# Causal self-attention in a decoder layer: one mask product per score unit, and a second pass over the tokens that reloads the split transposed rows

## The chip, the core and the metric

One core of one Trainium2 chip runs the whole program. The metric is the device time of one execution in microseconds (us); the median of the runs shown is 3043.39 us (3 runs, 3041.3 to 3044.64).

## What is computed

The reference is a decoder layer in float32 on 16 sequences of 256 tokens with 512 features: self-attention, cross-attention and a mixture of experts, each added to its input. Only the first part is changed:

```python
xn = (x - mean(x)) / sqrt(var(x) + 1e-5)
q, k, v = xn @ w_q, *split(xn @ w_kv)          # 16 query heads of 128, 4 groups of keys and values
s = where(row >= column, q @ k.T / sqrt(128), -inf)
x = x + (softmax(s) @ v) @ w_dense
```

Every float32 factor is split into a high and a low part, and a product is three matmuls: high by high, high by low, low by high.

## The kernel before

The function attention_phase works on pairs of sequences (512 tokens, 8 pairs) and on halves of the heads (8 query heads, 2 groups). It goes through all pairs twice, once for each half of the heads, since the split weights of one half fill the room there is: 16 pair steps, numbered 0 to 15 here. Steps 0 to 6 and 9 to 14 are loops over one body; step 7 ("turn") and step 8 ("fresh") also load and split the second half's weights, and step 15 ("last") prepares no further step.

The engines follow orders written out by hand and meet at counting semaphores. The order of a step is a loop over 16 units u, one head of one sequence each:

- TensorE (from L631): `scores` (L558) makes a unit's scores in one bank, ps_s: for the first 128 query rows three 128-column products and a mask matmul (L570: the identity as weights, the triangle `causal` as the moving data, added to the diagonal block), for the second 128 rows three 256-column products and a mask matmul. Then comes half of a query projection (`q_fill`, in units 0 to 11), in odd units from 3 on the product of probabilities and values (`values_product`, L589) of two earlier units, and `transposes` (L580) of the unit before: three 128 x 128 transposes of its probabilities into ps_pT. I call those three T(u). Units 12 to 15 have a quarter of the output product (`dense`) in place of the query projection. After the units come the next step's key, value and first query projections.
- VectorE and ScalarE make the softmax of a unit as a chain: row maxima (L399, L400), two exponentials with their sums on ScalarE (L289, L291), the reciprocal (L407), the scaling of the first block on VectorE (L409) and of the other two on GpSimd (L255); then T(u) on TensorE, and its high and low copies (L284, `pT_low_part` L412). Between these, in the same order, stand the splits of queries and contexts.
- For the step that follows, VectorE takes the statistics of x_in (L361, units 3 to 6) and writes the normalised rows xn (L371, units 9 to 12); TensorE transposes them in units 14 and 15 (`xT_fill` L520: 8 transposes in each, into ps_proj), and ScalarE and VectorE split the result into xT, high and low (XT_STEPS L51, L331, L374).
- SyncE issues the transfers: in every step the next x_in (1 MB), the residual rows acc (1 MB), and at the end the store of acc (L206 to L223).

The rows normalised in steps 8 to 15 are the same 8 pairs as in steps 0 to 7.

Of the kernel before, what the change touches and what calls it, by code (L numbers as in the profile page):

```python
# [20 lines left out]
P = 128  # L21
# [10 lines left out]
    eng.wait_ge(sem, value)  # L32


def attention_phase(nc, x_rows, w_q, w_kv, w_dense, x1_rows, TOKENS, HIDDEN, SEQ, HEADS, GROUPS):


    D = P
# [15 lines left out]
    with ExitStack() as ctx:  # L54
# [55 lines left out]
        veps_done = sem("veps_done")  # L110
        rstd_done = sem("rstd_done")
        xn_done = sem("xn_done")
        proj_filled = sem("proj_filled")
        proj_high = sem("proj_high")
        proj_low = sem("proj_low")
# [23 lines left out]
        def heads_context(c, n):  # L139

            m, b = unit(2 * n)
            return c[:, m // HPG, m % HPG:m % HPG + 2, b * SEQ:(b + 1) * SEQ]

        def tokens(rows, pair):
            return rows[pair].rearrange("(n p) h -> p n h", p=P)
# [45 lines left out]
        with nc.Block() as block:  # L191
            @block.sync
            def _(sp):
                sp.sem_inc(stored, 16)

                def load_weights(half, which):
                    for n in which:
                        _high, _low, raw, src = chunks(half)[n]
                        sp.dma_start(raw, src).then_inc(w_loaded[n], 16)

                sp.dma_start(x_in[:], tokens(x_rows, 0)).then_inc(x_loaded, 16)
                load_weights(0, KV)
                load_weights(0, QUERY)
                load_weights(0, DENSE)

                def body(t, kind, half):  # L206
                    if kind != "last":
                        wait_alone(sp, xn_done, TB * (t + 1), (consts, 6))
                        nxt = 0 if kind == "turn" else t + 1 - half * PAIRS
                        sp.dma_start(x_in[:], tokens(x_rows, nxt)).then_inc(x_loaded, 16)  # L210
                    if kind == "fresh":
                        load_weights(1, DENSE)
                    if kind == "turn":
                        sp.wait_ge(proj_filled, FILLS * t + KT + G + 2)
                        load_weights(1, KV)
                    wait_alone(sp, stored, 16 * (t + 1), (consts, 6))
                    rows = x_rows if half == 0 else x1_rows
                    sp.dma_start(acc[:], tokens(rows, t - half * PAIRS)).then_inc(acc_loaded, 16)
                    if kind == "turn":
                        sp.wait_ge(proj_filled, FILLS * (t + 1))  # L220
                        load_weights(1, QUERY)
                    wait_alone(sp, d_added, G * TB * (t + 1) + 1, (consts, 6))
                    sp.dma_start(tokens(x1_rows, t - half * PAIRS), acc[:]).then_inc(stored, 16)  # L223

                pairs(body)(sp)
                sp.wait_ge(stored, 16 * (HALVES * PAIRS + 1))

            @block.gpsimd
            def _(pool):
                nc.gpsimd.memset(ident[:], 0.0).then_inc(consts, 1)  # L230
                nc.gpsimd.memset(causal[:], 0.0).then_inc(consts, 1)
                nc.gpsimd.memset(minus_half[:], -0.5).then_inc(consts, 1)
                pool.wait_ge(consts, 3)
                nc.gpsimd.affine_select(out=ident[:], in_=ident[:], compare_op=ALU.not_equal, fill=1.0, base=0,
                                        pattern=[[-1, P]], channel_multiplier=1).then_inc(consts, 1)

                nc.gpsimd.affine_select(out=causal[:], in_=causal[:], compare_op=ALU.is_ge, fill=NEG, base=0,
                                        pattern=[[-1, P]], channel_multiplier=1).then_inc(consts, 1)
                pool.wait_ge(consts, 5)
                nc.gpsimd.tensor_copy(ident_b[:], ident[:]).then_inc(consts, 1)  # L240

                def norm_scale(t):

                    wait_alone(pool, aggr_done, TB * (t + 1), (consts, 6))
                    nc.gpsimd.tensor_scalar(veps[:], mv[:, :, 1], LN_EPS, None, ALU.add).then_inc(veps_done, 1)
                    pool.wait_ge(veps_done, t + 1)
                    nc.gpsimd.tensor_tensor(veps[:], veps[:], minus_half[:], ALU.pow).then_inc(rstd_done, 1)

                norm_scale(0)

                def body(t, kind, half):
                    for u in range(UNITS):
                        s = u % 2
                        wait_alone(pool, rinv_done, UNITS * t + u + 1, (consts, 6))
                        nc.gpsimd.tensor_scalar(probs[:, s, P:3 * P], probs[:, s, P:3 * P], rinv[:, s, 1:2], None,  # L255
                                                ALU.mult).then_inc(probs_done, 1)
                        if u == TB + 3 and kind != "last":
                            norm_scale(t + 1)

                pairs(body)(pool)  # L260

            @block.scalar
            def _(act):
# [53 lines left out]
                def body(t, kind, half):  # L317
                    last = kind == "last"
                    for u in range(UNITS):
                        if u:  # L320
                            exponentials(t, u)
                        if u % 2 and (u + 3) // 2 < NH:
                            query(t, (u + 3) // 2)
                        if u % 2 == 1 and u >= 3:
                            context(t, (u - 3) // 2)
                        if u >= 1:
                            probs_transposed(t, u - 1)
                        if u in XT_STEPS and not last:
                            for j in range(*XT_STEPS[u]):
                                act.wait_ge(proj_filled, FILLS * (t + 1) + j + 1)  # L330
                                nc.scalar.activation(xT[0][:, j, :], ps_proj[j % 2][:], ACT.Copy).then_inc(proj_high, 1)  # L331
                        if kind == "turn" and u in SPLIT_AT_TURN[0]:
                            weights_high(1, SPLIT_AT_TURN[0][u])
                        if kind == "fresh" and u in SPLIT_AT_FRESH[0]:
                            weights_high(1, SPLIT_AT_FRESH[0][u])
# [18 lines left out]
            def _(dve):  # L354
# [98 lines left out]
                def body(t, kind, half):  # L453
                    last = kind == "last"
                    for u in range(UNITS):
                        if u:
                            maxima(t, u)
                        if not last:

                            if 3 <= u < 3 + TB:  # L460
                                row_stats(t + 1, u - 3)
                            if u == TB + 3:
                                mean_and_variance(t + 1)
                            if TB + 5 <= u < 2 * TB + 5:
                                apply_norm(t + 1, u - TB - 5)
# [5 lines left out]
                            c_low_part(t, (u - 3) // 2)  # L471
                        if u >= 1:
                            pT_low_part(t, u - 1)
                        if not last:
                            if u in XT_STEPS:
                                xT_low(t + 1, *XT_STEPS[u])
                        if kind == "turn" and u in SPLIT_AT_TURN[1]:
                            weights_low(1, SPLIT_AT_TURN[1][u])
                        if kind == "fresh" and u in SPLIT_AT_FRESH[1]:
# [27 lines left out]
            def _(pe):  # L507
# [50 lines left out]
                def scores(t, u):  # L558

                    m, b = unit(u)  # L560
                    g, s = m // HPG, u % 2
                    if b == 0:
                        pe.wait_ge(proj_low, FILLS * t + 8 + m + 1)
                    for qb in range(2):
                        c0, n = qb * P, (qb + 1) * P
                        q0 = b * SEQ + qb * P
                        product3(ps_s[s][:, c0:c0 + n], qT, (slice(None), m % 4, slice(q0, q0 + P)),
                                 kT, (slice(None), g, slice(b * SEQ, b * SEQ + n)), True, False)

                        ins = nc.tensor.matmul(ps_s[s][:, c0 + n - P:c0 + n], ident_b[:], causal[:], start=False, stop=True)  # L570
                    ins.then_inc(s_filled, 1)

                def first_scores(t):

# [56 lines left out]
                def body(t, kind, half):  # L631
                    last = kind == "last"
                    for u in range(UNITS):
# [6 lines left out]
                            values_product(t, (u - 3) // 2)  # L640
                        if u >= 1:
                            transposes(t, u - 1)
                        if u in XT_STEPS and not last:
                            xT_fill(t + 1, *XT_STEPS[u])
                        if u == UNITS - 4:
                            pe.wait_ge(w_low, NCH * (half + 1))
                        if UNITS - 4 <= u:
# [1 line left out]
                    transposes(t, UNITS - 1)  # L649
                    if kind == "turn":  # L650
                        pe.wait_ge(w_low, NCH + KV[-1] + 1)
                    if not last:
                        k_fill(t + 1, 0)
                    if not last:
# [1645 lines left out]
def decoder_layer(nc, x, context, mask, mask_cols, a_wq, a_wkv, a_wd, x_wq, x_bq, x_wk, x_bk, x_wv, x_bv,  # L2300
# [9 lines left out]
    def by_512(t):  # L2310
        return t.rearrange("(g b) s h -> g (b s) h", b=BANK // S)

    attention_phase(nc, by_512(x), a_wq, a_wkv, a_wd, by_512(x1), B * S, H, S, HEADS, GROUPS)
    cross_attention_phase(nc, x1, context, mask, mask_cols, x_wq, x_bq, x_wk, x_bk, x_wv, x_bv, aux, rinv, x2)
    experts_phase(nc, out, f_wg, f_w13, f_w2, f_bias, *experts_scratch(nc))

# [43 lines left out]
```

## Time and profile before

| | |
|---|---|
| median of the runs shown | 3043.39 us |
| the profiled execution: its own time, its span | 3046.28 us, 3044.8 us |
| self-attention, within the span | 0 to about 1385 us |
| TensorE busy, whole span | 2656.2 us (87%) |
| VectorE, ScalarE, GpSimd busy, whole span | 1936.9, 1354.3, 1041.6 us |
| granted TensorE clock, mean | 0.944 |

Busy times of TensorE overlap, since matmuls are pipelined and their ends are modelled. What one matmul costs is read from the distance between starts.

### The profile page before, as it was taken

The numbers are of one execution on the slowest core, as the hardware profiler recorded it, in microseconds if no ns is written. First come the engines' busy times: TensorE is split into PE (matmuls) and PEld (weight loads), VectorE is DVE, ScalarE is ACT, GpSimd is POOL, SyncE is SP. The second block draws the span as 40 slices with busy tenths as digits, with TensorE's granted clock in tenths as the row PEclk, the third lists the DMA queues.
The fourth block names the chain that finished last, engine by engine and source line by source line (L and its number), as shares of the span: only waits on it lengthen the run. The fifth ranks groups of instructions, "written<-read, shape, count | busy, mean of one in ns | idle before, by whom it ended". The sixth has DMA issues, their size and how long they took to land. (4 is left out here: it accounts for less than half of the span.)

```text
span 3044.8 us, 49987 instructions
## 1 busy us (share of the span) xinstructions
PE 2656.2 (87%) x15042; PEld 1824.1 (60%) x15043; DVE 1936.9 (64%) x3971; ACT 1354.3 (44%) x2725; POOL 1041.6 (34%) x1209
## 2 busy tenths in 40 slices
PE   7999999999999999994788888988888533299997
PEld 6888888888888888882333333333333122166665
DVE  6555566656555566653788888888888368444443
ACT  4333344444333344431476667667767422122221
POOL 2111122221111122211355556556546346423322
PEclk9999999999999999996799999999999866599999
DMA  3111011122110011102767677677777364455554
GB/s 111 42 41 41 1 41 41 41 83 70 42 42 31 10 41 41 41 28 58 133 116 134 123 132 130 127 137 137 132 133 121 60 222 162 160 100 98 103 102 78
DMA packets 140496, 265.50 MB, mean 87 GB/s; under 512 B 39168, under 2 KB 42112, under 8 KB 138896
## 3 DMA queue, kind: packets, MB, share of 16 engines
q1 hardware_dynamic: 111712, 195.58, 28.9%
q0 software_dynamic: 24496, 60.72, 9.6%
q10 hardware_dynamic: 4224, 8.39, 0.7%
q8 instruction: 34, 0.56, 0.1%
q14 instruction: 30, 0.25, 0.0%
HBM read 139.43 MB, written 64.90 MB: 67 GB/s over the span
## 5 line engine op out<-in xcount | busy, mean ns | idle before, releaser
L1397 DVE TENSOR_REDUCE b_negmax<-b_ps_s 128x2 f32<-128x1024 f32 x512 | 616.6, 1221 | 121.6 <-PE b_ps_s L1533 117.4
L1272 ACT ACTIVATE b_probs<-b_ps_s 128x1024 f32<-128x1024 f32 x512 | 517.1, 1022 | 258.8 <-PE b_ps_s L1544 258.0
L255 POOL TENSOR_SCALAR probs<-probs,rinv 128x256 f32<-128x256 f32 x256 | 242.6, 948 | 1099.2 <-DVE rinv L407 1099.2
L289 ACT ACTIVATE probs<-ps_s,negmax 128x128 f32<-128x128 f32 x256 | 94.2, 368 | 480.8 <-DVE negmax L400 480.8
L1544 PE MATMUL b_ps_s<-b_stack 56*128 56x512 f32 x1024 | 253.5, 493 | 50.4 <-DVE b_negmax L1397 33.6
L1544 PEld LDWEIGHTS b_ps_s<-b_stack 56*128 56x128 f32 x1024 | 97.2, 187 | 333.2 <-issue 181.1
L1533 PE MATMUL b_ps_s<-b_stack 54*128 54x512 f32 x1024 | 230.0, 446 | 67.7 <-ACT b_probs L1272 49.7
L1555 PE MATMUL b_ps_o<-b_probs,b_v_stack 128*32 128x512 f32 x2048 | 282.6, 625 | 5.9 <-ACT b_probs L1272 5.9
L511 PE MATMUL ps_proj<-xT_h,wq_h 128*128 128x512 f32 x512 | 215.7, 421 | 0.0
L2150 POOL DMA_INDIRECT out<-e_y,e_place_int x71 | 110.8, 1561 | 276.4 <-DVE e_y L2213 147.0
L511 PE MATMUL ps_proj<-xT_h,wq_l 128*128 128x512 f32 x512 | 201.2, 393 | 0.0
L511 PE MATMUL ps_proj<-xT_l,wq_h 128*128 128x512 f32 x512 | 200.0, 391 | 0.0
L1533 PEld LDWEIGHTS b_ps_s<-b_stack 54*128 54x128 f32 x1024 | 101.8, 195 | 126.1 <-ACT b_probs L1272 78.6
L1155 POOL TENSOR_TENSOR b_out_tiles<-b_o_sb,b_out_tiles 128x512 f32<-128x512 f32 x64 | 82.5, 1290 | 258.1 <-DMA b_out_tiles<-row_sum_inverses 258.0
L511 PE MATMUL ps_s<-kT_h,qT_h 128*128 128x128 f32 (+1 forms) x512 | 164.3, 321 | 0.0
L511 PE MATMUL ps_d<-wd_h,cT_h 128*128 128x512 f32 x384 | 158.1, 412 | 1.4 <-DVE cT_l L356 1.4
L407 DVE RECIPROCAL rinv<-rowsum 128x2 f32<-128x2 f32 x256 | 42.3, 165 | 178.9 <-ACT probs L291 178.9
L2287 PE MATMUL e_ps_h<-c_w_h,e_xT_l 128*128 x284 | 152.1, 536 | 0.0
L511 PE MATMUL ps_d<-wd_h,cT_l 128*128 128x512 f32 x384 | 151.2, 394 | 0.0
L511 PE MATMUL ps_d<-wd_l,cT_h 128*128 128x512 f32 x384 | 150.6, 392 | 0.0
L511 PE MATMUL ps_s<-kT_l,qT_h 128*128 128x128 f32 (+1 forms) x512 | 142.4, 278 | 0.0
L356 DVE TENSOR_TENSOR pT_l<-ps_pT,pT_h 128x384 fp32r<-128x384 f32 x256 | 140.6, 549 | 2.6 <-ACT pT_h L284 2.6
(278 smaller groups left out, 6757.3 us busy)
## 6 DMA issues: line engine op xcount, KB each, us to landing
b_stack<-b_split SPq DMA_DIRECT2D x240, 128.0 KB
e_row<-rows_by_expert SPq DMA_DIRECT2D x71, 258.0 KB, 3.2
x_in<-in_x SPq DMA_DIRECT2D x16, 1024.0 KB, 7.5
x<-acc SPq DMA_DIRECT2D x16, 1024.0 KB, 5.1
b_out_tiles<-row_sum_inverses SPq DMA_DIRECT2D x64, 256.0 KB
b_stack<-b_late SPq DMA_DIRECT2D x96, 128.0 KB
acc<-in_x SPq DMA_DIRECT2D x8, 1024.0 KB, 5.8
acc<-x SPq DMA_DIRECT2D x8, 1024.0 KB, 5.8
```

The lines of the kernel that those rows point to most:

```text
L255: nc.gpsimd.tensor_scalar(probs[:, s, P:3 * P], probs[:, s, P:3 * P], rinv[:, s, 1:2], None, ALU.mult).then_inc(probs_done, 1)
L289: nc.scalar.activation(probs[:, s, 0:P], ps_s[s][:, 0:P], ACT.Exp, bias=negmax[:, s, 0:1], accum_out=rowsum[:, s, 0:1])
L356: return nc.vector.tensor_tensor(dst, ps, h.bitcast(F32), ALU.subtract)
L511: ins = nc.tensor.matmul(out, w[a][w_at], m[b][m_at], start=st, stop=en)
L1155: nc.gpsimd.tensor_tensor(r_b[:, q, :], o_sb[:, q, :], r_b[:, q, :], ALU.mult).then_inc(o_scaled, 1)
L1272: nc.scalar.activation(probs[:, k % 2, p, :, :], ps[:], ACT.Exp, scale=0.25).then_inc(e_done, 1)
L1397: nc.vector.tensor_reduce(negmax[:, k, p, :], ps[:], AX.X, ALU.max, negate=True).then_inc(m_reduced, 1)
L1533: ins = nc.tensor.matmul(ps[:, i, :], stack[rows, quad, 0, p, k * P:(k + 1) * P], stack[rows, quad, 1, p, :], start=True, stop=True)
L1544: ins = nc.tensor.matmul(ps[:, i, :], stack[rows, q, 1, p, k * P:(k + 1) * P], stack[rows, q, 0, p, :], start=True, stop=True)
L1555: ins = nc.tensor.matmul(ps_o[32 * h:32 * h + 32, :], v_stack[:, k, HQ * q + h, :], probs[:, k % 2, h // 2, h % 2, :], start=(k == 0), sto ...
L2150: nc.gpsimd.indirect_dma_start(out, bass.IndirectOffsetOnAxis(place_int[i][:], 0), y[i][:], None, compute_op=ALU.add).then_inc(y_out[i], 16)
L2287: ins = nc.tensor.matmul(ps_h[i][:], xT[a][:, i, j, :], w13[c][:, bass.ds(e, 1), j, :].rearrange("p o f -> p (o f)"), start=(m == 0), stop ...
```

## The change

A unit's mask is added once, after all six products: the triangle is read twice (a stride of zero) and added to the two diagonal blocks in one matmul of 256 columns. The first product of the unit alone opens the accumulation in the bank.

In steps 0 to 7 the two parts of xT (1 MB each) are stored to a new buffer in DRAM. In steps 7 to 14, `given` is true: statistics, normalisation, transposes and splits for the next step are left out, the load of x_in too, and two 1 MB loads bring xT back once the last query projection of the step has read the old one. The semaphore counts that those operations raised (16 per step) are raised by hand in unit 15.

```diff
+        def given(kind, half):
+            return kind == "turn" or half == 1 and kind != "last"
+        def made(kind, half):
+            return kind == "plain" and half == 0
@@ SyncE @@
                 def body(t, kind, half):
-                    if kind != "last":
+                    if kind == "plain" and half == 0:
                         wait_alone(sp, xn_done, TB * (t + 1), (consts, 6))
-                        nxt = 0 if kind == "turn" else t + 1 - half * PAIRS
-                        sp.dma_start(x_in[:], tokens(x_rows, nxt)).then_inc(x_loaded, 16)
+                        sp.dma_start(x_in[:], tokens(x_rows, t + 1)).then_inc(x_loaded, 16)
+                    if half == 0:
+                        wait_alone(sp, proj_low, FILLS * t + KT, (consts, 6))
+                        for i in range(2):
+                            sp.dma_start(xT_pairs[t, i], xT[i][:].bitcast(F32)).then_inc(xT_stored, 16)
...
                     if kind == "turn":
-                        sp.wait_ge(proj_filled, FILLS * (t + 1))
+                        sp.wait_ge(xT_stored, 32 * PAIRS)
+                    if given(kind, half):
+                        wait_alone(sp, proj_filled, FILLS * (t + 1), (consts, 6))
+                        for i in range(2):
+                            sp.dma_start(xT[i][:].bitcast(F32), xT_pairs[t + 1 - PAIRS, i]).then_inc(xT_loaded, 16)
+                    if kind == "turn":
                         load_weights(1, QUERY)
@@ ScalarE @@
-                        if u in XT_STEPS and not last:
+                        if u == UNITS - 1 and given(kind, half):
+                            act.wait_ge(proj_filled, FILLS * (t + 1) + KT)
+                            act.sem_inc(proj_high, KT)
+                        if u in XT_STEPS and made(kind, half):
+                            if u == UNITS - 2:
+                                act.wait_ge(xT_stored, 32 * (t + 1))
@@ VectorE: statistics and norm, then the counts @@
-                        if not last:
+                        if made(kind, half):
...
+                        if u == UNITS - 1 and given(kind, half):
+                            dve.wait_ge(proj_high, FILLS * (t + 1) + KT)
+                            dve.sem_inc(proj_low, KT)
...
-                                 kT, (slice(None), g, slice(b * SEQ, b * SEQ + n)), True, False)
-
-                        ins = nc.tensor.matmul(ps_s[s][:, c0 + n - P:c0 + n], ident_b[:], causal[:], start=False, stop=True)
-                    ins.then_inc(s_filled, 1)
+                                 kT, (slice(None), g, slice(b * SEQ, b * SEQ + n)), qb == 0, False)
+
+                    diagonal = ps_s[s][:].rearrange("p (c k) -> p c k", c=BANK // P)[:, 0:3:2, :]
+                    nc.tensor.matmul(diagonal, ident_b[:], causal[:, None, :].to_broadcast([P, 2, P]),
+                                     start=False, stop=True).then_inc(s_filled, 1)
@@ TensorE @@
-                        if u in XT_STEPS and not last:
+                        if u in XT_STEPS and made(kind, half):
                             xT_fill(t + 1, *XT_STEPS[u])
+                        if u == UNITS - 1 and given(kind, half):
+                            pe.wait_ge(proj_low, FILLS * (t + 1))
+                            pe.sem_inc(proj_filled, KT)
...
+                    if given(kind, half):
+                        pe.wait_ge(xT_loaded, 32 * (t + 2 - PAIRS))
                     if not last:
                         k_fill(t + 1, 0)
```

How TensorE's rows move, in the loop of steps 9 to 14 at unit 14 (scores, T(13), the transposes of xn, the first dense product). Before:

```order
L511 MATMUL ps_s<-kT_h,qT_l 128x128
L570 MATMUL ps_s<-causal,ident_b 128x128
L511 MATMUL ps_s<-kT_h,qT_h 128x256
L511 MATMUL ps_s<-kT_l,qT_h 128x256
L511 MATMUL ps_s<-kT_h,qT_l 128x256
L570 MATMUL ps_s<-causal,ident_b 128x128
L586 MATMUL ps_pT<-ident,probs 128x128 x3
L522 ISA
L518 ISA
L526 MATMUL ps_proj<-ident,xn 128x128 x8
L610 REGISTER_ALU
L511 MATMUL ps_d<-wd_h,cT_h 128x512
```

With the change:

```order
L538 MATMUL ps_s<-kT_h,qT_l 128x128
L538 MATMUL ps_s<-kT_h,qT_h 128x256
L538 MATMUL ps_s<-kT_l,qT_h 128x256
L538 MATMUL ps_s<-kT_h,qT_l 128x256
L598 MATMUL ps_s<-causal,ident_b 128x2x128
L614 MATMUL ps_pT<-ident,probs 128x128 x3
L638 REGISTER_ALU
L538 MATMUL ps_d<-wd_h,cT_h 128x512
```

One mask matmul of the unit is gone and the other has twice the columns; T(13) is followed by the dense product at once. In the loop of steps 0 to 6 the eight transposes stay.

SyncE's transfers in the loop of steps 0 to 6, before:

```order
L210 DMA x_in<-in_x 128x4x512
L30 REGISTER_ALU
L218 ISA
L218 DMA acc<-in_x 128x4x512
L30 ISA
L223 DMA x<-acc 128x4x512
```

With the change:

```order
L219 DMA x_in<-in_x 128x4x512
L30 ISA
L223 ISA
L223 DMA normalised_x_split<-xT_h 128x2048
L223 ISA
L223 DMA normalised_x_split<-xT_l 128x2048
L30 REGISTER_ALU
L231 ISA
L231 DMA acc<-in_x 128x4x512
```

The two stores stand right behind the load of x_in, and the load of acc behind them. In steps 7 to 14 two loads of xT stand between the load and the store of acc, in step 7 also ahead of the query weights.

## Rows read from the trace of the kernel before

**Rows 1.** Windows: us, busy us (count) by engine, granted clock, DMA share, GB/s
```profile
500.00:1000.00 500.00, 494.35 (x2920) 427.84 (x2918) 294.26 (x712) 200.03 (x597) 91.62 (x101) 1.00 0.14 49
1400.00:2300.00 900.00, 756.98 (x4540) 317.20 (x4542) 726.26 (x862) 583.16 (x690) 484.17 (x646) 0.93 0.70 127
```

**Rows 2.** Timeline of TensorE, step 11, unit 15: start, duration, line, out<-moving,weights
```profile
1030.10 0.27 PE L511 MATMUL ps_s<-kT_h,qT_l 128*128 128x128 f32 x1
1030.22 0.23 PE L570 MATMUL ps_s<-causal,ident_b 128*128 128x128 bf16 x1
1030.26 0.36 PE L511 MATMUL ps_s<-kT_h,qT_h 128*128 128x256 f32 x1
1030.46 0.28 PE L511 MATMUL ps_s<-kT_l,qT_h 128*128 128x256 f32 x1
1030.58 0.28 PE L511 MATMUL ps_s<-kT_h,qT_l 128*128 128x256 f32 x1
1030.70 0.23 PE L570 MATMUL ps_s<-causal,ident_b 128*128 128x128 bf16 x1
...
1031.06 0.39 PE L511 MATMUL ps_c<-pT_l,v_h 128*128 128x512 f32 x1
```

**Rows 3.** Timeline of TensorE, step 11: scores(1), T(8), T(10), T(11), next keys
```profile
982.50 0.23 PE L570 MATMUL ps_s<-causal,ident_b 128*128 128x128 bf16 x1
...
1009.24 0.49 PE L586 MATMUL ps_pT<-ident,probs 128*128 128x128 f32 x3
...
1015.49 0.49 PE L586 MATMUL ps_pT<-ident,probs 128*128 128x128 f32 x3
...
1016.99 0.52 PE L586 MATMUL ps_pT<-ident,probs 128*128 128x128 f32 x3 [0.17 <-POOL probs L255]
...
1036.08 0.48 PE L511 MATMUL ps_proj<-xT_h,wkv_h 128*128 128x512 f32 x1
```

**Rows 4.** Timeline of VectorE, step 12: reciprocals of units 8 and 10
```profile
1091.81 0.17 DVE L407 RECIPROCAL rinv<-rowsum 128x2 f32<-128x2 f32 x1 [0.98 <-ACT probs L291]
...
1098.03 0.17 DVE L407 RECIPROCAL rinv<-rowsum 128x2 f32<-128x2 f32 x1 [0.53 <-ACT probs L291]
```

**Rows 5.** Timeline of TensorE, step 15: end of scores(1), and T(11)
```profile
1322.88 0.23 PE L570 MATMUL ps_s<-causal,ident_b 128*128 128x128 bf16 x1
...
1356.80 0.50 PE L586 MATMUL ps_pT<-ident,probs 128*128 128x128 f32 x3
```

**Rows 6.** Timeline of TensorE: T(13) and T(15) in step 14, then in step 15
```profile
1281.02 0.50 PE L586 MATMUL ps_pT<-ident,probs 128*128 128x128 f32 x3
...
1290.88 0.49 PE L586 MATMUL ps_pT<-ident,probs 128*128 128x128 f32 x3
...
1365.75 0.50 PE L586 MATMUL ps_pT<-ident,probs 128*128 128x128 f32 x3
...
1373.89 0.49 PE L586 MATMUL ps_pT<-ident,probs 128*128 128x128 f32 x3
```

**Rows 7.** Timeline of SyncE's queue: stores of acc that end steps 5, 6, 8 and 14
```profile
550.05 0.40 SPq L223 DMA_DIRECT2D x<-acc  x1
634.80 0.40 SPq L223 DMA_DIRECT2D x<-acc  x1
...
811.59 0.39 SPq L223 DMA_DIRECT2D x<-acc  x1
...
1321.80 0.40 SPq L223 DMA_DIRECT2D x<-acc  x1
```

**Rows 8.** Waits: who waited for whom, us in total, times, longest
```profile
DVE stats L361 <- DMA x_in<-in_x: 18.2, 15, 6.6
```

**Rows 9.** Tile x_in, step 12 alone: no load queued behind it for 4 us
```profile
DMA to landing us min/median/max: 7.4/7.4/7.4
```

**Rows 10.** Tile x_in, step 8 alone: two 1 MB weight loads queued right behind it
```profile
DMA to landing us min/median/max: 7.6/7.6/7.6
```

**Rows 11.** Tile wq_raw, step 7: two 1 MB loads issued together
```profile
DMA to landing us min/median/max: 6.1/7.2/8.2
```

More of the change, by code:

```diff
@@ L32, in wait_alone, with attention_phase @@
     eng.wait_ge(sem, value)
-def attention_phase(nc, x_rows, w_q, w_kv, w_dense, x1_rows, TOKENS, HIDDEN, SEQ, HEADS, GROUPS):
+def attention_phase(nc, x_rows, w_q, w_kv, w_dense, xT_pairs, x1_rows, TOKENS, HIDDEN, SEQ, HEADS, GROUPS):
     D = P
@@ L112, in attention_phase @@
         xn_done = sem("xn_done")
+        xT_stored = sem("xT_stored")
+        xT_loaded = sem("xT_loaded")
         proj_filled = sem("proj_filled")
@@ L256, in body @@
                                                 ALU.mult).then_inc(probs_done, 1)
-                        if u == TB + 3 and kind != "last":
+                        if u == TB + 3 and made(kind, half):
                             norm_scale(t + 1)
@@ L473, in body @@
                             pT_low_part(t, u - 1)
-                        if not last:
-                            if u in XT_STEPS:
-                                xT_low(t + 1, *XT_STEPS[u])
+                        if made(kind, half) and u in XT_STEPS:
+                            if u == UNITS - 2:
+                                dve.wait_ge(xT_stored, 32 * (t + 1))
+                            xT_low(t + 1, *XT_STEPS[u])
+                        if u == UNITS - 1 and given(kind, half):
+                            dve.wait_ge(proj_high, FILLS * (t + 1) + KT)
+                            dve.sem_inc(proj_low, KT)
                         if kind == "turn" and u in SPLIT_AT_TURN[1]:
@@ L2311, in by_512 @@
         return t.rearrange("(g b) s h -> g (b s) h", b=BANK // S)
-    attention_phase(nc, by_512(x), a_wq, a_wkv, a_wd, by_512(x1), B * S, H, S, HEADS, GROUPS)
+    xT_pairs = nc.dram_tensor("normalised_x_split", [B * S // BANK, 2, P, H // P, BANK], F32, kind="Internal").ap()
+    attention_phase(nc, by_512(x), a_wq, a_wkv, a_wd, xT_pairs, by_512(x1), B * S, H, S, HEADS, GROUPS)
     cross_attention_phase(nc, x1, context, mask, mask_cols, x_wq, x_bq, x_wk, x_bk, x_wv, x_bv, aux, rinv, x2)
```

## The prediction

> **What bounds the kernel now.** I read the windows first: from 500 to 1000 us TensorE is busy for 494.35 of 500 us at a granted clock of 1.00 (the 2.4 GHz level), while VectorE has 294.26 us [rows 1]. By that table self-attention is bound by TensorE, and every matmul taken out would be a gain. The timelines, read second, show that this holds for only a part of each step. T(11), the transposes of unit 11, starts in step 11 with a wait for GpSimd's scaled probabilities [rows 3]. From the mask that ends scores(1) to T(11) it is 1016.99 - 982.50 = 34.49 us there, and in step 15, where nothing is normalised, 1356.80 - 1322.88 = 33.92 us [rows 3, 5]. Inside this stretch TensorE takes 1015.49 - 1009.24 = 6.25 us for two units [rows 3]. VectorE's loop over two units takes 1098.03 - 1091.81 = 6.22 us, and the only thing that it waits for in it is ScalarE's exponentials (0.98 us, or 0.53 us where a row of xn is written inside that wait) [rows 4]. So the two run in step, and the softmax chain is only 0.03 us per two units faster than TensorE. I therefore split a step in two: the **chain stretch**, from scores(1) to T(11), where TensorE can gain no more than the chain allows, and the **dense stretch**, from T(11) through the dense products, the next keys, values and queries to the next scores(1), where TensorE alone sets the pace.
>
> **The masks.** In unit 15 of step 11 products of 128 and of 256 columns start at the same distance: 1030.22 - 1030.10 = 0.12 us before the first mask, 1030.58 - 1030.46 = 0.12 us between 256-column products [rows 2]. From the last 128-column product to the second 256-column one it is 1030.46 - 1030.10 = 0.36 us, three such slots, so the first mask costs a slot of 0.12 us although it streams only 128 columns [rows 2]. From the second mask to the second product behind it, 0.36 us passes, of which a 512-column product takes most; no more than about 0.12 us is the mask's [rows 2]. The change removes one slot per unit. The other mask streams 256 columns, which fit a slot as the products show. Its price is not in the trace: nothing at the least, another 0.12 us at the most. I take nothing, since doubling the columns costs the products nothing.
>
> In the dense stretch lie scores 13, 14, 15 and the next step's 0 and 1: 5 units in 16 steps, 80 x 0.12 = **9.6 us gained** (bounds 0 and 9.6).
>
> In the chain stretch lie scores 2 to 12, 176 in all. There TensorE needs 33.92 - 11 x 0.12 = 32.6 us of its own, but the chain's loop stays at 6.22 us. What TensorE saves it then waits at T(11), or before the products of probabilities and values. The gain is 0.03 us for each of 5.5 loops, 0.16 us per step, in the 8 steps where neither a late x_in nor a weight split holds the chain (0 and 9 to 15): **1.3 us gained** (bounds 0 and 176 x 0.12 = 21.1).
>
> The chain starts when the mask of scores(1) ends. With twice the columns that may be up to a slot later; I take half, 16 x 0.06 = **1.0 us lost** (0 to 1.9).
>
> **The second pass.** T(13) to T(15) takes 1290.88 - 1281.02 = 9.86 us in step 14, where 16 transposes of xn lie between, and 1373.89 - 1365.75 = 8.14 us in step 15, which prepares no step and has none [rows 6]. So the row for a step without them exists: 1.72 us. In steps 7 to 14 that is 8 x 1.72 = **13.8 us gained**. The transposes also hid the softmax of units 13 to 15; with them gone T(14) and T(15) could wait, but step 15 had no such wait in these 8.14 us. The counts raised by hand add a wait on TensorE in unit 15, behind T(14), for query splits that ended some units before; ScalarE and VectorE follow it behind their own work on unit 14. Nothing is queued there that is near its time, so I count zero, at worst the 0.17 us that a late semaphore cost at T(11), 8 x 0.17 = 1.4 us [rows 3].
>
> Without statistics the chain no longer waits for x_in in unit 3. VectorE waited 18.2 us for it in 15 steps, 6.6 us of that at the start of the program [rows 8]. Only what shows up at T(11) counts: steps 9 to 14 took (1321.80 - 811.59) / 6 = 85.04 us each, step 6, which was hardly held, 634.80 - 550.05 = 84.75 us [rows 7]. That is 6 x 0.29 = **1.7 us gained**. The statistics and the norm themselves lay in the wait for the exponentials and give nothing back.
>
> Steps 7 and 8 split weights inside the chain stretch; their excess stays.
>
> **The transfers.** Steps 0 to 7 store 2 MB of xT right behind the load of x_in. In steps 1 to 6 x_in is what the chain waits for, so whatever these stores cost it is paid in full. Alone it lands 7.4 us after its issue, with 2 MB of weight loads queued behind it 7.6 us [rows 9, 10]. I take 0.2 us for the stores too, 6 x 0.2 = **1.2 us lost**. And since scores(1) comes one slot sooner after the store that x_in follows, the chain waits 0.12 us longer: 6 x 0.12 = **0.7 us lost**. Acc lands some us later behind the stores; it is first added in unit 12, 30 us on. The stores have the whole step before xT is written again.
>
> The loads of xT are released by the last query projection, ahead of T(10); the keys that need them start at 1036.08, 20.6 us after T(10) at 1015.49 [rows 3]. Two loads of 1 MB land within 8.2 us [rows 11], so 12 us are left, 10 after the gains. In step 7 the query weights stand behind them: two more MB at the 2.1 us between the landings of the two loads, some 12.5 us in all, still before unit 15 splits them. So the loads are hidden by the dense products; without that cover they would cost 8 us in each of 8 steps.
>
> **The sum.** 9.6 + 1.3 + 13.8 + 1.7 - 1.0 - 1.2 - 0.7 = 23.5 us gained. The profiled execution took 3046.28 us, which is 2.9 us above the median of the runs, 3043.39 us; against its own time the sum gives 3022.8, against the median **3020 us**, 0.8% less. What follows self-attention is bound elsewhere (VectorE has 726.26 of 900 us there [rows 1]) and is not touched.
>
> **Rivals.**
>
> *The masks count everywhere.* If the chain followed TensorE, because VectorE's 6.22 us were held by TensorE after all, all 256 slots would come off: 30.7 + 13.8 us, about 2999 us. For it speaks that the two rates are so close. Against it speaks that the waits in the loop name only the exponentials [rows 4], and T(11) waits already [rows 3].
>
> *Columns cost what they are.* The wide mask could take as long as the two narrow ones. Then the terms of 9.6 and 1.3 us vanish, and 12.6 us are left: about 3031 us. Against it stands the equal distance of 128- and 256-column products [rows 2]. For it: the mask is the only matmul here in bfloat16, and its weights may load faster than those of its neighbours, so that its slot is not theirs. The Trainium skill says it plainly (TensorE: Matmul & The Clock Gate, Back-to-back issue gap): an isolated matmul at full clock takes its columns divided by 2.4 GHz plus 2.5 ns. By that rule, an estimate, two masks of 128 columns take 112 ns and one of 256 takes 109, and the merge gains next to nothing; the 0.12 us of rows 2 at 128 columns disagrees with it, since weights change at every matmul here.
>
> *x_in comes late: slower.* If the engines that move data share their time between x_in and the two stores behind it, the statistics of unit 3 hold the chain in steps 1 to 6, and each us is paid six times. Now x_in lands 7.4 us after issue with one 1 MB store ahead of it, 3.7 us per MB; two MB more in front would be 7.4 us, 44 us in all: about 3064 us. It turns the sign from 4 us of delay on. Against it: two loads behind x_in cost 0.2 us [rows 9, 10]; stores behind it are not in the trace.
>
> **How the numbers follow.** Forecast 0.69, masks everywhere 0.08, columns 0.16, late x_in 0.05, and 0.02 for no visible change. The forecast's own range takes the doubled mask's cost (up to 9.6 us less gain), the handshake, and half of the chain's bound on the other side (10 us more): 3009 to 3030. With most of the columns case it holds about 8 in 10; masks everywhere and late x_in stay outside. About 0.2%, 6 us, is what can be told from no change. Faster by more than that: 0.69 + 0.08 + 0.16, less a little for a sum of small losses, 0.92; same 0.03; slower 0.05.
>
> **What would show it.** Right: T(13) to T(15) near 8.1 us in steps 9 to 14, less one mask slot each; scores of a unit 0.12 us shorter; the dense stretch shorter by about 0.6 us in steps 0 to 6 and by 2.3 us in steps 7 to 14; the stretch from scores(1) to T(11) near 33.8 us in steps 9 to 15 and no shorter than before in steps 1 to 6; TensorE's wait for GpSimd's probabilities at T(11), only a few us now, grown to 10 us or so, since it arrives up to 1.2 us early in each step; x_in landing within 8 us of its issue; keys that never wait for xT. Wrong: the chain stretch at 32.6 us (masks everywhere); a distance of 0.18 us or more that the wide mask takes to itself (columns); x_in landing after 11 us (late x_in).

## The result and the profile after

The changed kernel takes 3028.2 us (median of 6 runs, 3020.36 to 3031.79) against 3042.35 us before (6 runs): a ratio of 0.9951, 95% interval 0.9937 to 0.9965. It is faster, by 14.2 us where 23.5 were forecast. The time lies inside the forecast's range of 3009 to 3030 us, but close to its slow end and nearer to the 3031 us of the rival on columns than to 3020; only the stretches below tell the two apart.

What follows self-attention is not touched, but its time differs from run to run (from T(11) of step 15 to the end, the profiled executions of the kernels below take 1676 to 1691 us), and so does the end of step 15. I therefore compare the runs below by the **steps**: from the mask of scores(1) in step 0 to T(11) in step 15. Within them the same stretch repeats to some hundredths of a us. Before, the steps take 1356.80 - 41.25 = 1315.54 us ([rows 5], and the mask's start in step 0). The timeline of TensorE (start, duration, line, out<-moving,weights) after, in the second fence, gives 1340.18 - 40.87 = 1299.31 us, 16.2 less:

```profile
41.25 0.23 PE L570 MATMUL ps_s<-causal,ident_b 128*128 128x128 bf16 x1
```
```profile
40.87 0.28 PE L598 MATMUL ps_s<-causal,ident_b 128*128 128x256 bf16 x1
...
1004.71 0.28 PE L538 MATMUL ps_s<-kT_h,qT_l 128*128 128x128 f32 x1
1004.82 0.33 PE L538 MATMUL ps_s<-kT_h,qT_h 128*128 128x256 f32 x1
1004.99 0.28 PE L538 MATMUL ps_s<-kT_l,qT_h 128*128 128x256 f32 x1
1005.11 0.28 PE L538 MATMUL ps_s<-kT_h,qT_l 128*128 128x256 f32 x1
1005.23 0.28 PE L598 MATMUL ps_s<-causal,ident_b 128*128 128x256 bf16 x1
1005.27 0.48 PE L538 MATMUL ps_proj<-xT_h,wq_h 128*128 128x512 f32 x1
1005.59 0.39 PE L538 MATMUL ps_proj<-xT_l,wq_h 128*128 128x512 f32 x1
...
1340.18 0.52 PE L614 MATMUL ps_pT<-ident,probs 128*128 128x128 f32 x3 [0.42 <-POOL probs L273]
```

The unit in the middle answers to [rows 2]. From the last 128-column product to the second 256-column one it is now 1004.99 - 1004.71 = 0.28 us (0.36 before): the narrow mask between them had cost 0.08 us, not 0.12, since a 256-column product behind a 128-column one holds its place for 0.17 us anyway. Ahead of a 512-column product the wide mask takes nothing for itself: from the last product before it to the second 512-column product it is 1005.59 - 1005.11 = 0.48 us, as with the narrow one (1031.06 - 1030.58). In unit 14 it does cost something, since T(13) stands right behind it. Step 11 before, and after in the second fence:

```profile
1025.79 0.28 PE L511 MATMUL ps_s<-kT_h,qT_l 128*128 128x256 f32 x1
...
1025.98 0.50 PE L586 MATMUL ps_pT<-ident,probs 128*128 128x128 f32 x3
```
```profile
1018.20 0.28 PE L538 MATMUL ps_s<-kT_h,qT_l 128*128 128x256 f32 x1
...
1018.44 0.49 PE L614 MATMUL ps_pT<-ident,probs 128*128 128x128 f32 x3
```

The transposes start 0.24 us after the last product in place of 0.19; in all 16 steps it is 0.24 or 0.25 us in place of 0.18 or 0.19.

The timeline of all engines after, step 12 (answers to [rows 3, 4]):

```profile
1058.36 0.28 PE L598 MATMUL ps_s<-causal,ident_b 128*128 128x256 bf16 x1
...
1082.10 0.17 DVE L430 RECIPROCAL rinv<-rowsum 128x2 f32<-128x2 f32 x1 [0.98 <-ACT probs L309]
...
1084.34 0.49 PE L614 MATMUL ps_pT<-ident,probs 128*128 128x128 f32 x3
...
1088.33 0.17 DVE L430 RECIPROCAL rinv<-rowsum 128x2 f32<-128x2 f32 x1 [0.98 <-ACT probs L309]
...
1090.56 0.49 PE L614 MATMUL ps_pT<-ident,probs 128*128 128x128 f32 x3
...
1092.22 0.52 PE L614 MATMUL ps_pT<-ident,probs 128*128 128x128 f32 x3 [0.36 <-POOL probs L273]
...
1141.03 0.28 PE L598 MATMUL ps_s<-causal,ident_b 128*128 128x256 bf16 x1
...
1266.40 0.49 PE L614 MATMUL ps_pT<-ident,probs 128*128 128x128 f32 x3
...
1274.46 0.49 PE L614 MATMUL ps_pT<-ident,probs 128*128 128x128 f32 x3
```

The chain stretch is 1092.22 - 1058.36 = 33.86 us, the dense stretch 1141.03 - 1092.22 = 48.81 us. The reciprocals of units 8 and 10 stand 6.23 us apart, T(8) and T(10) 6.22: TensorE now follows VectorE's loop, and waits at T(11). The last two rows are T(13) and T(15) of step 14: 8.06 us (9.86 before [rows 6]).

The waits after (total, times, longest), and the landing of the six loads of x_in in steps 1 to 6, 7.4 us before (median):

```profile
DVE stats L384 <- DMA x_in<-in_x: 15.9, 7, 6.9
PE ps_c L538 <- DVE pT_l L379: 8.8, 11, 2.4
PE ps_pT L614 <- POOL probs L273: 7.2, 18, 1.2
```
```profile
DMA to landing us min/median/max: 8.0/8.0/8.2
```

Without the first wait, 6.9 us at the start, each of the six steps waits (15.9 - 6.9) / 6 = 1.5 us for x_in. The windows after: TensorE is nearly as full as in [rows 1], VectorE has 24 us less.

```profile
500.00:1000.00 500.00, 491.38 (x2822) 421.81 (x2821) 270.75 (x661) 197.17 (x601) 89.42 (x96) 1.00 0.18 63
```

The stretches, each the mean over its steps, from the timelines' starts (us). The chain stretches of steps 0, 7 and 8 are not in a column, but count in the last one:

| | dense, 0 to 6 | dense, 7 to 14 | chain, 1 to 6 | chain, 9 to 15 | steps, whole |
|---|---|---|---|---|---|
| before | 50.84 | 50.84 | 34.14 | 34.15 | 1315.5 |
| after | 50.55 | 48.80 | 34.86 | 33.85 | 1299.3 |
| merge alone | 50.55 | 50.54 | 34.23 | 34.14 | 1312.0 |
| pass alone | 50.84 | 49.10 | 34.85 | 33.91 | 1303.9 |
| x rows early | 50.56 | 48.81 | 33.81 | 33.81 | 1292.8 |
| stores behind acc | 50.54 | 48.81 | 34.32 | 33.84 | 1296.0 |
| even low parts moved | 50.52 | 48.79 | 33.60 | 33.21 | 1283.4 |
| both | 50.53 | 48.79 | 33.20 | 33.21 | 1281.1 |
| both, two masks | 50.84 | 49.10 | 33.92 | 33.91 | 1296.2 |

### The profile page after: what moved, and what is told of

Its sections match the earlier page's. It is cut to its first block and busy times, and to the rows that moved or that the text cites. A ratio compares the mean times of both kernels' runs of the same rounds, so it can differ in the third digit from the quotient of the medians.

```text
span 3024.9 us, 49083 instructions
## 1 busy us (share of the span) xinstructions
PE 2617.0 (87%) x14658; PEld 1775.3 (59%) x14659; DVE 1883.4 (62%) x3843; ACT 1333.0 (44%) x2693; POOL 1029.4 (34%) x1193
## 5 line engine op out<-in xcount | busy, mean ns | idle before, releaser
L538 PE MATMUL ps_s<-kT_h,qT_h 128*128 128x128 f32 (+1 forms) x512 | 156.3, 305 | 0.0
```

The lines of the kernel that those rows point to most:

```text
L538: ins = nc.tensor.matmul(out, w[a][w_at], m[b][m_at], start=st, stop=en)
```

## Experiments

**The merge alone.** The kernel before with the one wide mask.

```diff
-                        ins = nc.tensor.matmul(ps_s[s][:, c0 + n - P:c0 + n], ident_b[:], causal[:], ...)
+                    nc.tensor.matmul(diagonal, ident_b[:], causal[:, None, :].to_broadcast([P, 2, P]), ...)
```

> The kernel before with the merged mask alone; both passes normalise. Theory (a removed mask is worth about 0.06 us where TensorE sets the pace and nothing in the chain stretch): the dense stretch is 50.55 us in every step (before 50.84), the chain stretch 33.9 to 34.6 us as before, the store that ends self-attention comes 3 to 5 us before 1391.9 us, the time falls by 3 to 5 us. Rival 'columns' (the wide mask costs as much as two): dense stretch 50.84, no gain. Rival 'a full slot of 0.12 us, lost elsewhere': dense stretch 50.24, self-attention 9 us shorter.

Measured: 3041.78 us, ratio 0.9992 (0.9976 to 1.0008). The interval holds 1, so the time shows no gain, and the 3 to 5 us that I had expected of it are not shown there. The steps, where the same stretch repeats closely, lose 3.5 us: 0.29 us in each dense stretch (0.058 per mask), 4.4 in all, less 0.9 us that the chain stretches grow by. Those of steps 9 to 15 stay, those of steps 1 to 6 grow by 0.1 us each. The store that ends step 15 goes out 4.4 us sooner, as expected.

**The pass alone.** The changed kernel with the two masks of before.

> The changed kernel with the two separate masks of before. Theory: dense stretch 50.84 in steps 0 to 6 and 49.1 in steps 7 to 14 (16 transposes less, 1.73 us); chain stretch of steps 1 to 6 about 34.7 us (before a mean of 34.14), because x_in lands 0.6 us later with the stores behind it; of steps 9 to 15 about 33.9; self-attention 11 to 12 us shorter. Rival 'the merge costs as much as it gives': the same time as the changed kernel, 15.5 us shorter.

Measured: 3029.88 us, ratio 0.9964 (0.9952 to 0.9977), steps 11.6 us shorter. Dense stretch of steps 7 to 14: 50.84 - 49.10 = 1.74 us less; chain stretch of steps 9 to 15 down to 33.91 us, of steps 1 to 6 up to 34.85. The two halves nearly add up: 3.5 + 11.6 = 15.1 against 16.2. The dense stretches add up exactly; the 1.1 us that are missing lie in the chain stretches.

**x rows early.** SyncE loads the x rows of a step ahead of the store that ends the step before, so that the stores of xT come much later.

```diff
-                        sp.dma_start(x_in[:], tokens(x_rows, t + 1)).then_inc(x_loaded, 16)
...
+                    if early:
+                        wait_alone(sp, xn_done, TB * (t + 2), (consts, 6))
+                        sp.dma_start(x_in[:], tokens(x_rows, t + 2)).then_inc(x_loaded, 16)
                     wait_alone(sp, d_added, G * TB * (t + 1) + 1, (consts, 6))
                     sp.dma_start(tokens(x1_rows, t - half * PAIRS), acc[:]).then_inc(stored, 16)
```

> The changed kernel with x_in of steps 1 to 6 loaded ahead of the store that ends the step before, some 20 us earlier. Theory (what steps 1 to 6 lost is the wait for x_in, made longer by the two stores behind it): chain stretch of steps 1 to 6 from 34.86 us (mean) to 33.9, as in steps 9 to 15; self-attention 6 us shorter than in the changed kernel. Rival (the stores slow down the softmax chain itself, or the statistics do): the chain stretch stays over 34.5 us.

Measured: 3017.46 us, ratio 0.9920 (0.9901 to 0.9938). The steps are 6.6 us shorter than in the changed kernel; the store that ends step 15 goes out 9.5 us sooner, but 2.9 of these lie behind T(11). The loads land in 5.1 us (median of steps 2 to 6), and no chain stretch waits for them.

```profile
DMA to landing us min/median/max: 5.0/5.1/5.2
```

**Stores behind acc.** The changed kernel with the stores of xT issued behind the load of acc.

> The changed kernel with the two stores of xT issued behind the load of acc in place of ahead of it, so that nothing is queued behind x_in for some 4 us. Theory (the stores make x_in land 0.65 us later): x_in lands 7.2 to 7.8 us after its issue as before (changed kernel 8.0 to 8.2), chain stretch of steps 1 to 6 about 34.3 us in place of 34.86, self-attention 3 to 4 us shorter. Rival (x_in lands late because of the loads and stores ahead of it, not behind): landing stays at 8.0 to 8.2 us, no gain.

Measured: 3018.43 us, ratio 0.9924 (0.9907 to 0.9940); steps 3.3 us shorter than in the changed kernel. Behind x_in now stands the load of acc, issued 4 us or more later as in the kernel before, and the stores behind that. The landing is back near the 7.4 us of before, with a wider spread than expected:

```profile
DMA to landing us min/median/max: 7.0/7.6/8.0
```

**All low parts one unit later**, into VectorE's wait for the exponentials, to shorten VectorE's loop.

```diff
                             maxima(t, u)
+                        if u >= 2:
+                            pT_low_part(t, u - 2)
...
-                        if u >= 1:
-                            pT_low_part(t, u - 1)
...
+                    pT_low_part(t, UNITS - 2)
                     pT_low_part(t, UNITS - 1)
```

> The changed kernel with the low part of the transposed probabilities made one unit later, between a unit's maxima and its reciprocal, where VectorE waits for the exponentials anyway. TensorE's instructions are the same. Theory (the chain stretch is bound by VectorE's loop, not by TensorE): the loop loses 2 x 0.47 us per two units and TensorE takes over; the chain stretch of steps 9 to 15 falls from 33.85 us to what TensorE needs, 33.92 - 11 x 0.06 = 33.2; self-attention 5 to 9 us shorter than in the changed kernel. Rival (TensorE holds the chain stretch already): 33.85 us stay, or more, since the products of probabilities and values then wait for their low parts.

Measured: 3071.87 us, ratio 1.0091 (1.0063 to 1.0118), dense stretch 3.0 us longer (53.54 and 51.78). The edit delays the low parts that the products of probabilities and values need. TensorE waits for them 41 times now, 33 of these in the dense stretches; in the changed kernel it waits 11 times:

```profile
PE ps_c L539 <- DVE pT_l L379: 48.7, 41, 4.0
```

The same edit on top of the early x rows:

> x_in loaded early and the low parts in the wait for the exponentials, both on the changed kernel. Theory: the chain stretch is 33.2 us in steps 1 to 6 and 9 to 15, and shorter in step 8, whose weight splits fill VectorE; self-attention ends 9 to 14 us before that with x_in early alone (1366.8 us); the time is 0.990 or less of the kernel before. Rival: 33.8 us in the chain stretch as with x_in early alone, the same time as that one.

Measured: 3065.51 us, ratio 1.0071 (1.0050 to 1.0092), the same loss. My expectation missed in both. The chain stretch of steps 9 to 15 is 33.9 us in both, which is what the rival of the first run named, together with a reason, the late low parts. In step 12 the first two matmuls of each product of probabilities and values start 0.30 to 0.34 us apart there, 0.22 to 0.23 in the kernel before, as late low parts would have it. So neither run tells whether VectorE's loop holds the stretch too.

**The mask in float32r.** The kernel before with the identity and the triangle of the mask in the products' type, in a single run.

> The kernel before with its two masks per unit, identity and triangle in float32r in place of bfloat16. Theory (the first mask cost only about 0.08 us because its weights are bfloat16 and load faster than a product's, which take 0.12): a unit of the dense stretch grows by up to 0.04 us per mask, the dense stretch from 50.84 to 51.0 to 51.3 us; from the last 128-column product to the second 256-column one 0.36 us becomes 0.40 or more. Rival (the slot of a mask does not hang on its type; the 256-column product behind a 128-column one is slow by itself): 0.36 and 50.84 us as before.

Measured: 3051.11 us, which alone says nothing beside the 3033.59 to 3056.25 us of the kernel before; steps 6.5 us longer, dense stretch 51.03 us (50.84 before). The timeline of unit 15 in step 11:

```profile
1030.10 0.27 PE L511 MATMUL ps_s<-kT_h,qT_l 128*128 128x128 f32 x1
1030.21 0.27 PE L570 MATMUL ps_s<-causal,ident_b 128*128 128x128 f32 x1
1030.32 0.33 PE L511 MATMUL ps_s<-kT_h,qT_h 128*128 128x256 f32 x1
1030.49 0.28 PE L511 MATMUL ps_s<-kT_l,qT_h 128*128 128x256 f32 x1
```

0.39 us in place of 0.36: with float32r weights the narrow mask has a whole slot of 0.11 us. That is just under the 0.40 that I had expected; the 51.03 us lies within what I had. In bfloat16 the mask takes 0.03 us less than this slot.

**The even low parts alone.** Only every second unit's low part moves; those that the products wait for last stay.

```diff
+                        if u >= 2 and u % 2 == 0:
+                            pT_low_part(t, u - 2)
...
-                        if u >= 1:
+                        if u % 2 == 0 and u >= 2 or u == UNITS - 1:
                             pT_low_part(t, u - 1)
```

> The changed kernel, with the low parts of the even units' transposed probabilities alone moved on VectorE, from the unit behind them to the next one, between its maxima and its normaliser, where VectorE waits for ScalarE's exponentials. The odd units' low parts, which the products of probabilities and values wait for last, stay. Theory (in steps 9 to 15 the chain stretch goes at the pace of VectorE's loop over two units): the loop loses one low part of about 0.47 us per two units as far as TensorE lets it, down to TensorE's own 6.1 us or so; the chain stretch of steps 9 to 15 falls from 33.85 us to 33.0 to 33.5, that of steps 1 to 6 too, while the dense stretch stays at 50.55 and 48.80 us; the store that ends step 15 goes out 5 to 12 us sooner than 1376.35, the time is 3016 to 3023 us. Rival (TensorE itself already sets the stretch, or the exponentials do): 33.85 stays within 0.1 us and the store within 2 us. Second rival (an even unit's low part is late too, as all of them were): the dense stretch grows by 1 us or more and the kernel is slower than the changed one.

Measured: 3009.96 us, ratio 0.9873 (0.9850 to 0.9896), steps 15.9 us shorter than in the changed kernel. The chain stretch of steps 9 to 15 falls to 33.21 us. That of steps 1 to 6 falls to 33.60, 0.1 above the expected range: there x_in is waited for. The time is 6 us below the range that I had expected and the store goes out 16.1 us sooner, not 5 to 12: the expectation counts steps 1 to 6 and 9 to 15 alone, but the chain stretches of steps 0, 7 and 8 fall too, by 0.7, 1.4 and 1.5 us.

**Both**: early x rows and even low parts.

> The same edit on the version that loads the x rows of steps 1 to 6 ahead of the store that ends the step before. Theory: both gains add, the chain stretch is 33.0 to 33.5 us in all of steps 1 to 6 and 9 to 15, the store that ends step 15 goes out at 1355 to 1362 us (1366.84 without the edit), the time is 3005 to 3012 us. Rival (TensorE or the exponentials hold the stretch): 33.8 stays, the store goes out at 1366 to 1368, the time is 3016 to 3019 us.

Measured: 3009.49 us, ratio 0.9887 (0.9869 to 0.9905), steps 11.7 us shorter than with the early x rows alone; 33.20 to 33.21 us in all the steps named, time and store as expected. This version and the one before it beat both kernels; their ratios overlap.

**Both, with two masks.**

> The version with the x rows loaded early and the even low parts moved, with the two mask matmuls of before in each unit again; all else as in that version. There the chain stretch is 33.21 us in steps 1 to 6 and 9 to 15. Theory (with VectorE's loop out of the way TensorE itself sets the chain stretch, so that the 11 masks in it count as they do in the dense stretch, 0.06 us each): the chain stretch grows by 0.64 us to 33.8 to 33.9, the dense stretch by 0.29 us to 50.82 and 49.08; the store that ends step 15 goes out at 1355.5 + 4.4 + 16 x 0.64 = 1370 us, the time is 3020 to 3026 us. Rival (something else, the exponentials or the steps of the softmax one behind the other, holds the stretch at 33.21 now): it stays within 0.1 us, only the dense stretch grows, and the store goes out at 1360 us.

Measured: 3022.61 us, ratio 0.9940 (0.9917 to 0.9963). The chain stretch is 33.92 us, 0.02 above what the theory gave; the store went out at 1373.78 us, 4 later than expected, most of it ahead of the steps and behind T(11): the steps themselves grew by 15.1 us, with 4.4 + 10.2 expected. T(8) and T(10), with two masks and, in the second fence, with one:

```profile
1082.27 0.49 PE L624 MATMUL ps_pT<-ident,probs 128*128 128x128 f32 x3
...
1088.51 0.49 PE L624 MATMUL ps_pT<-ident,probs 128*128 128x128 f32 x3
```
```profile
1068.99 0.49 PE L625 MATMUL ps_pT<-ident,probs 128*128 128x128 f32 x3
...
1075.11 0.49 PE L625 MATMUL ps_pT<-ident,probs 128*128 128x128 f32 x3
```

6.24 us against 6.12. With VectorE out of the way TensorE sets the stretch, and there 11 masks are worth 33.92 - 33.21 = 0.71 us per step.

## Why the prediction came out as it did

The sign and the main mechanism held: where TensorE sets the pace, work taken out of it is time gained, and elsewhere next to nothing is. Three terms of the sum were mis-sized, all on the optimistic side: the masks in the dense stretch, those in the chain stretch, and the late x_in.

- **Masks in the dense stretch: the step that failed.** I read 0.36 us as "three such slots" of 0.12, and took 9.6 us, 8.6 net of the wider mask's end. Measured: 0.058 us net, 80 of them 4.6 us. Equal distances between products of 256 columns do not price what stands between one of 128 and one of 256: of the 0.36 us only 0.08 were the mask's. That a mask costs less than a slot is a matter of its type, as the rival on columns had suspected: with float32r it takes 0.11 us, and the 10 masks of a dense stretch cost 0.19 us more. The weights of the mask load in 97 ns on the mean, those of the score products in 191. The wide mask is not free either, as I took it to be: five masks at 0.08 would be 0.39 us per dense stretch, of which 0.29 are gained. The 0.05 us ahead of T(13) in unit 14 are half of the difference; the rest is spread in hundredths. The rows by form (mask, score product):

```profile
L598 PEld LDWEIGHTS ps_s<-causal,ident_b 128*128 128x128 bf16 x256 | 24.8, 97 | 11.3
```
```profile
L538 PEld LDWEIGHTS ps_s<-kT_l,qT_h 128*128 128x128 f32 x512 | 98.0, 191 | 3.1
```

  The Trainium skill (TensorE: Matmul & The Clock Gate, Weight-path perf modes) has it that 128 columns of weights that are not float32 load faster; the trace agrees, 97 against 191 ns. The rule for an isolated matmul that the prediction took from the Trainium skill (same page, Back-to-back issue gap) would have the merge gain next to nothing; the trace disagrees, with 0.058 us per mask, though it disagrees with my 0.12 as much.
- **Chain stretch.** That TensorE there "can gain no more than the chain allows" is shown. The merge gives 33.91 - 33.85 = 0.06 us per step in steps 9 to 15 (I had 0.16; other kernels with the merge have 33.81 to 33.84, so 0.06 to 0.10), and 0.71 once VectorE's loop is shorter. In step 0, which I had counted in, the stretch grows by 0.14 us (33.92 to 34.06). With two masks the same shorter loop gives nothing (33.91 us in steps 9 to 15 with it and without): there TensorE itself holds the stretches that do not wait for x_in, with the chain 0.06 us ahead, as the prediction read from 6.25 and 6.22 us.
- **Transposes.** 13.8 us forecast, 8 x 1.74 = 13.9 measured in the pass alone; T(13) to T(15) takes 8.06 us. What they hid beside it shows nowhere.
- **Wait for x_in in steps 9 to 14.** 1.7 us forecast; these steps' chain stretches, 34.19 us on the mean before, are 33.91 in the pass alone: 1.6 us in six steps.
- **x_in late in steps 1 to 6: mis-sized.** 1.9 us forecast (6 x 0.32), 6 x (34.86 - 34.14) = 4.3 measured. I priced stores by the loads behind x_in in [rows 10], 0.2 us, from one landing each; those of steps 1 to 6 before range from 6.9 to 7.8 us, so two single ones could not show 0.2. With the stores it landed 0.6 later. That it is their place is shown from two sides: with the stores behind acc the stretch is 34.32, with the load early 33.81. The rival's mechanism acts, far from its 4 us.
- **Transfers of xT.** Hidden as argued: no wait of the keys for xT is in the trace. In the turn the last query weights land some 13.8 us after the first of the four loads is issued (670.66 us), where 12.5 was worked out; ScalarE splits them from 689.4 us on.
- **The wait at T(11)** grew from 2.7 to 7.2 us, not 10. The masks that let TensorE come early are worth about half of what I had; in steps 9 to 15 each T(11) waits 0.35 to 0.42 us.

With the measured sizes the steps' sum is 75 x 0.058 + 13.9 + 1.6 + 7 x 0.06 - 4.3 = 16.0. Step 7's chain stretch, 36.13 us where it was 36.44, adds 0.3, and step 0's takes 0.1, against 16.2 measured.

## What to carry to other kernels

Price a small matmul by the distance of its neighbours without it, not by one slot: its type, the step between widths and what stands right behind it count. When two engines run within a few hundredths of a us of each other, relieving one is worth only that margin; look for what to move on the other at the same time: the merge and the even low parts each gave little or nothing in the chain stretch alone, and 0.7 us in each step together. And issue a load that a chain waits for ahead of stores that nobody waits for.

## What the runs showed of the hardware

- Two 1 MB stores issued right behind a 1 MB load delay its landing from 7.4 to 8.0 us (medians of six; before, they range from 6.9 to 7.8); the same load issued ahead of a step's last store lands in 5.1 us.
- A float32r product of 256 columns behind one of 128 starts its successor 0.17 us later, behind one of 256 columns 0.12.
- The weights of a bfloat16 mask load in 97 ns, float32r ones in 190; between float32r products the mask takes 0.08 us and 0.11.
